# Score banks, row transposition and unit placement in layer A of a two-layer attention kernel

### What is the reference?

```python
def attn(x, Wk, bk, Wv, bv, Wf, bf):           # layer A, on layernorm(x)
    Q = split_heads(x, 16)                     # (8, 16, 512, 8)
    K = split_heads(x @ Wk + bk, 16)
    V = split_heads(x @ Wv + bv, 16)           # 32 columns per head
    attn = softmax(Q @ K.T + causal_mask)
    o = merge_heads(attn @ V)
    return x + gelu(o) @ Wf + bf

def ffn(x, w_q, w_k, w_gate, value_experts, output_experts):   # layer F, on layernorm(x)
    q, k = heads(x @ w_q, 8), heads(x @ w_k, 8)                # 64 columns per head
    gates = sigmoid(heads(x @ w_gate, 8))
    gm = one_hot(argmax(gates)) * gates
    values = einsum('bhne,ehdk,bnd->bhnk', gm, value_experts, x)
    out = softmax(q * SCALE @ k.T + causal_mask) @ values
    return einsum('bhne,ehkd,bhnk->bhnd', gm, output_experts, out).sum(axis=1)

x = x + attn(layernorm(x), ...)
x = x + ffn(layernorm(x), ...)
```

### What was edited?

Layer A's scores get a third bank, `ps_m0`, in the first 24 units (`u % 3`), and a fifth in the last 24. Three score units instead of two are made ahead of the last maximum units. The rows of groups 1 to 3 are no longer transposed into a bank of their own but into the last columns of the bank of the score unit of stage 1, `j == 2` (it uses columns 0 to 383); ScalarE waits for that unit and copies the rows before its exponential. Before, the transposition came after the unit `j == 0` of stage 1. Three first maximum units of the next sequence are made ahead of layer F's last weighing instead of two, with the product of its first value tile between them. Some output products and copies are placed at other units.

```diff
@@ -33,6 +33,7 @@
 STAGES = 3
 TILES = (((3, 0),), ((1, 0), (0, 256)), ((2, 0),))
 WIDE = 24
+SCORE_BANKS = {"A": 3, "F": 2}
 EXP_LN = "natural_log_exp_and_others"
 UNITS = {k: GROUPS * STAGES * HG[k] for k in "AF"}
 NST = GROUPS * STAGES
@@ -59,6 +60,7 @@
         ("F", "acc", 0): 1, ("F", "out", 0): 5, ("A", "W", 0): 4}
 BANK.update({(k, "T", g): 0 for k in "AF" for g in range(GROUPS)})
 BANK["F", "T", 0] = 6
+BANK["A", "T", 0] = 2
 BANK.update({("A", "V", t): (6, 2, 0, 3)[t] for t in range(T)})
 
 
@@ -105,14 +107,20 @@
 NEGATE_A, TRANSPOSE_A = 21, 23
 
 
-SCORES_AT = 10
+SCORES_AT, SCORES_FIRST = 10, 3
+
+
+
+BESIDE = ('A',)
+ROWS_WITH = {"A": 2, "F": 0}
 
 
 
 FIRST_IDLE, IDLE = 6, 256
 
 
-VALUE_AT = {2: 0, 3: 1, 5: 2, 7: 3}
+AHEAD = 3
+VALUE_AT = {3: 0, 4: 1, 6: 2, 8: 3}
 
 
 def pre_units(a):
@@ -128,7 +136,7 @@
 OUTPUTS.update({("pre", n): [] for n in range(STAGES * HG["A"])})
 OUTPUTS.update({("A", u): [] for u in range(3 * STAGES * HG["A"])})
 STEPS_AT = [("F", 14 + 5 * m // 4) for m in range(OUTPUTS_F)] + [("pre", n) for n in (2, 5, 8, 11)]
-STEPS_AT += [("A", u) for u in (1, 2, 4, 7, 11, 15, 19, 23, 27, 31)]
+STEPS_AT += [("A", u) for u in (1, 3, 5, 7, 10, 13, 16, 19, 23, 27)]
 for u, step in enumerate(STEPS_AT):
     OUTPUTS[step].append(u)
 
@@ -137,13 +145,13 @@
 PREP = {"q1": 0, "q2": 0, "K": 1, "k0": 1, "k_rest": 2, "k1": 3, "k2": 4}
 
 
-PRODUCTS_AT = {35: T * E - TURN - 1, 39: T * E - TURN}
-LAST_AT = {(36 + n if n else 33): T * E - TURN + n for n in range(TURN)}
+PRODUCTS_AT = {31: T * E - TURN - 1, 39: T * E - TURN}
+LAST_AT = {(35 + n if n else 31): T * E - TURN + n for n in range(TURN)}
 
 
 
 NEXT_AT, NEXT_X_AT = 44, 28
-SUMS_AT = 8
+SUMS_AT = 10
 HOTS_AT = {4: (0,)}
 
 
@@ -263,7 +271,20 @@
 
         def score_bank(k, u):
 
-            return (ps_exp + ps_max)[u % 4] if k == "A" and u >= WIDE else ps_exp[u % 2]
+            if k == "A":
+                return (ps_exp + ps_max + ps_m[0:1])[(u - WIDE) % 5] if u >= WIDE else (ps_exp + ps_m[0:1])[u % 3]
+            return ps_exp[u % 2]
+
+
+        def rows_unit(k, g):
+
+            return ((g - 1) * STAGES + 1) * HG[k] + ROWS_WITH[k]
+
+        def transposed_at(k, g):
+
+            if g == 0 or k not in BESIDE:
+                return ps_m[BANK[(k, "T", g)]], 0
+            return score_bank(k, rows_unit(k, g)), 384
 
 
         parts_d = {n: nc.dram_tensor(f"parts_{n}", (PARTS, DH, HEADS["A"], S), BF16).ap() for n in "qk"}
@@ -620,25 +641,37 @@
                 last.then_inc(max_ready[k].sem, 1)
 
             def maxima_transposed(k, b, g):
-                dst = free(k, "T", g, (t_done[k], b, g + 1))
+                if g == 0 or k not in BESIDE:
+                    if k == "A" and exp_done["F"].count(b - 1, UNITS["F"] - 1):
+                        pe.wait_ge(exp_done["F"].sem, exp_done["F"].count(b - 1, UNITS["F"] - 1))
+                    free(k, "T", g, (t_done[k], b, g + 1))
+                else:
+                    score_bank_free(k, b, rows_unit(k, g))
+                dst, c = transposed_at(k, g)
                 pe.wait_ge(neg_ready[k].sem, neg_ready[k].count(b, g + 1))
                 if k == "A":
-                    nc.tensor.transpose(dst[:].bitcast(BF16)[0:48, 0:P], nm_a[:, g % 2, :], ident_b[:]
+                    nc.tensor.transpose(dst[:].bitcast(BF16)[0:48, 2 * c:2 * c + P], nm_a[:, g % 2, :], ident_b[:]
                                         ).then_inc(t_ready[k].sem, 1)
                 else:
-                    nc.tensor.transpose(dst[0:16, 0:P], nm_f[:, g % 2, :], ident_sb[:]).then_inc(t_ready[k].sem, 1)
-
-            def score_unit(k, b, g, s, j):
-
-                u, h = (g * STAGES + s) * HG[k] + j, g * HG[k] + j
+                    nc.tensor.transpose(dst[0:16, c:c + P], nm_f[:, g % 2, :], ident_sb[:]).then_inc(t_ready[k].sem, 1)
+
+            def score_bank_free(k, b, u):
+
                 if k == "A" and u in (WIDE + 2, WIDE + 3):
                     pe.wait_ge(max_done["A"].sem, max_done["A"].count(b, UNITS["A"]))
-                elif u >= 2:
-                    pe.wait_ge(exp_done[k].sem, exp_done[k].count(b, u - 3 if k == "A" and u >= WIDE + 4 else u - 1))
+                elif k == "A" and u >= WIDE + 4:
+                    pe.wait_ge(exp_done[k].sem, exp_done[k].count(b, u - 4))
+                elif u >= SCORE_BANKS[k]:
+                    pe.wait_ge(exp_done[k].sem, exp_done[k].count(b, u + 1 - SCORE_BANKS[k]))
                 elif k == "A":
                     pe.wait_ge(va.sem, va.count(b, T))
                 else:
-                    pe.wait_ge(chosen.sem, chosen.count(b, choices(T * E - 1 + u)))
+                    pe.wait_ge(chosen.sem, chosen.count(b, choices(min(T * E - 1 + u, T * E))))
+
+            def score_unit(k, b, g, s, j):
+
+                u, h = (g * STAGES + s) * HG[k] + j, g * HG[k] + j
+                score_bank_free(k, b, u)
                 dst = score_bank(k, u)
                 if s == 0:
                     last = score(k, dst[:], h, (KK[k], tile(0)), (Q[k], slice(0, S)), True)
@@ -719,7 +752,7 @@
 
                 n_units = STAGES * HG["A"]
                 for n, (g, m) in enumerate(pre_units(a)):
-                    if a > 0 and n < 2:
+                    if a > 0 and n < AHEAD:
                         continue
                     if m == 0:
                         pe.wait_ge(restacked_a[g].sem, restacked_a[g].count(a, 16 * RESTACK["A"]))
@@ -727,8 +760,8 @@
                         value_a(a, VALUE_AT[n])
                     if g == 2 and m == SCORES_AT:
                         rows_arrived(a, 0)
-                        score_unit("A", a, 0, 0, 0)
-                        score_unit("A", a, 0, 0, 1)
+                        for j in range(SCORES_FIRST):
+                            score_unit("A", a, 0, 0, j)
                     max_unit("A", a, g, m)
                     if a > 0 and g == 2:
                         outputs(a - 1, "pre", m)
@@ -743,7 +776,9 @@
                         n = g * STAGES + s
                         for j in range(HG["A"]):
                             u = n * HG["A"] + j
-                            if u >= 2:
+                            if s == 1 and j == ROWS_WITH["A"] and g + 1 < GROUPS:
+                                maxima_transposed("A", a, g + 1)
+                            if u >= SCORES_FIRST:
                                 score_unit("A", a, g, s, j)
                             if u in LATE:
                                 if LATE[u] == 0:
@@ -753,8 +788,6 @@
                                 outputs(a - 1, "A", u)
                             elif u in PRODUCTS_AT:
                                 product(a - 1, PRODUCTS_AT[u])
-                            if s == 1 and j == 0 and g + 1 < GROUPS:
-                                maxima_transposed("A", a, g + 1)
                         if n > 0:
                             weigh("A", a, n - 1)
                 product(a - 1, T * E - TURN + 1)
@@ -792,8 +825,9 @@
                         if n > 0:
                             weigh("F", f, n - 1)
                 if f + 1 < B:
-                    value_a(f + 1, 0)
-                    for g, m in pre_units(f + 1)[:2]:
+                    for n, (g, m) in enumerate(pre_units(f + 1)[:AHEAD]):
+                        if n == 2:
+                            value_a(f + 1, 0)
                         if m == 0:
                             pe.wait_ge(restacked_a[g].sem, restacked_a[g].count(f + 1, 16 * RESTACK["A"]))
                         max_unit("A", f + 1, g, m)
@@ -884,14 +918,17 @@
                 copy(part(4), rest).then_inc(k2.sem, 1)
 
             def maxima(k, b, g):
-                act.wait_ge(t_ready[k].sem, t_ready[k].count(b, g + 1))
-                src = ps_m[BANK[(k, "T", g)]]
+                if g == 0 or k not in BESIDE:
+                    act.wait_ge(t_ready[k].sem, t_ready[k].count(b, g + 1))
+                else:
+                    act.wait_ge(s_ready[k].sem, s_ready[k].count(b, rows_unit(k, g) + 1))
+                src, c = transposed_at(k, g)
                 if mrow[k][g % 2].count(b, 16 * MROWS[k] * (g // 2)):
                     act.wait_ge(mrow[k][g % 2].sem, mrow[k][g % 2].count(b, 16 * MROWS[k] * (g // 2)))
                 if k == "A":
-                    copy(mt_a[:, g % 2, :], src[:].bitcast(BF16)[0:48, 0:P]).then_inc(t_done[k].sem, 1)
+                    copy(mt_a[:, g % 2, :], src[:].bitcast(BF16)[0:48, 2 * c:2 * c + P]).then_inc(t_done[k].sem, 1)
                 else:
-                    copy(mt_f[:, g % 2, :], src[0:16, 0:P]).then_inc(t_done[k].sem, 1)
+                    copy(mt_f[:, g % 2, :], src[0:16, c:c + P]).then_inc(t_done[k].sem, 1)
 
             def repeat_hots(f, p):
 
@@ -974,8 +1011,8 @@
                 n_units = STAGES * HG[k]
                 for g, m in pre_units(b) if k == "A" else ():
                     if g == 2 and m == SCORES_AT:
-                        weights(k, b, 0, 0)
-                        weights(k, b, 0, 1)
```

(8 more changed lines are left out.)

### Where does the old version spend its time?

One profiled execution on the slowest core, in us unless ns is written; L12 is line 12 of the kernel. 1 busy time (PEld: TensorE's weight loads), 2 busy tenths in 40 slices (PEclk: granted clock), 3 DMA queues, 4 the chain that ended last, 5 costly groups with the idle time before them and its releaser, 6 DMA issues.

```text
span 1226.4 us, 20153 instructions
## 1 busy us (share of the span) xinstructions
PE 1130.3 (92%) x5846; PEld 644.6 (53%) x5846; DVE 862.7 (70%) x2715; ACT 941.2 (77%) x2639; POOL 364.0 (30%) x460
## 2 busy tenths in 40 slices
PE   5989998999989999899989999899998999989998
PEld 3536753376434764357543675347643575435743
DVE  5735867678765878569676687767876597856844
ACT  3985898858986789867997589876898578986751
POOL 1024314432234223252233421442232432323310
PEclk9999999999999999999999999999999999999999
DMA  5311232022210233003320123202231033300220
GB/s 192 72 69 48 50 108 64 5 61 69 83 53 4 71 87 98 11 3 79 106 71 11 47 51 106 64 5 62 78 88 38 4 79 89 87 3 26 56 71 9
DMA packets 43647, 72.75 MB, mean 59 GB/s; under 512 B 9664, under 2 KB 25408, under 8 KB 43216
## 3 DMA queue, kind: packets, MB, share of 16 engines
q1 hardware_dynamic: 42142, 66.95, 20.3%
q10 hardware_dynamic: 1394, 4.50, 1.4%
HBM read 45.34 MB, written 8.80 MB: 44 GB/s over the span
## 4 chain that ended last, share of the span: by engine, by line
PE 64%; ACT 15%; DVE 12%; issue 5%; DMA 2%; POOL 1%; SPq 1%; ACTq 0%; DVEq 0%; POOLq 0%
PE ps_m L698 15%; PE ps_o L678 10%; ACT masked L919 7%; ACT pt L970 6%; PE ps_max L587 5%; PE ps_exp L587 4%; DVE masked L1310 4%; PE ps_m L496 3%; PE ps_exp L589 3%; PE ps_exp L496 3%; PE ps_m L498 3%; PE ps_m L497 3%; PE ps_exp L498 2%; PE ps_max L814 2%; PE ps_exp L497 2%
## 5 line engine op out<-in xcount | busy, mean ns | idle before, releaser
L1310 DVE CUSTOM_DVE_ANT_0 masked<-ps_max,mask 128x512 f32<-128x512 f32 (+3 forms) x768 | 350.1, 487 | 169.5 <-PE ps_max L587 101.2
L919 ACT ACTIVATE masked<-masked,low 128x512 f32<-128x512 f32 (+3 forms) x768 | 423.1, 554 | 52.4 <-DVE low L1310 50.8
L1177 POOL TENSOR_SCALAR_AFFINE_SELECT pt<-pt 128x512 f32<-128x512 f32 (+2 forms) x192 | 143.6, 748 | 556.1 <-ACT pt L970 556.1
L970 ACT ACTIVATE pt<-ps_exp 128x384 f32<-128x384 f32 (+1 forms) x480 | 237.4, 517 | 75.7 <-PE ps_exp L587 48.3
L678 PE MATMUL ps_o<-pt,val 128*32 128x128 f32 (+6 forms) x1536 | 178.7, 445 | 6.8 <-POOL pt L1177 6.8
L698 PE MATMUL ps_m<-at,oe_sb 128*128 128x512 f32 x300 | 154.3, 601 | 1.9 <-DVE at L1361 1.8
L919 ACT ACTIVATION_READ_ACCUMULATOR masked<-masked,low 128x1 f32 x768 | 147.2, 192 | 0.0
L587 PE MATMUL ps_max<-s2k,s1q 72*128 72x512 bf16 (+3 forms) x512 | 121.7, 304 | 21.3 <-DVE low L1310 14.0
L1361 DVE TENSOR_TENSOR at<-osb,hots 128x512 f32<-128x512 f32 x150 | 103.2, 689 | 29.8 <-PE ps_m L698 29.8
L587 PE MATMUL ps_exp<-s1q,s2k 75*128 75x384 bf16 (+3 forms) x384 | 90.7, 304 | 30.8 <-ACT pt L970 30.5
L678 PEld LDWEIGHTS ps_o<-pt,val 128*32 128x32 f32 (+1 forms) x1536 | 51.7, 117 | 106.8 <-issue 75.2
(11 more groups left out here) (188 smaller groups left out, 2019.4 us busy)
## 6 DMA issues: line engine op xcount, KB each, us to landing
hots<-hot_d SPq DMA_DIRECT2D x48, 256.0 KB, 4.8
s1q<-parts_q SPq DMA_DIRECT2D x96, 96.0 KB
s2k<-parts_k SPq DMA_DIRECT2D x93, 96.0 KB
s1q<-pt SPq DMA_DIRECT2D x64, 128.0 KB, 2.3
s1k<-pt SPq DMA_DIRECT2D x64, 128.0 KB, 2.3
hots<-hot_d ACTq DMA_DIRECT2D x16, 256.0 KB, 4.8
parts_q<-pt SPq DMA_DIRECT2D x24, 128.0 KB, 2.3
parts_k<-pt SPq DMA_DIRECT2D x24, 128.0 KB, 3.9
```

Of the source, the lines that this page charges most:

```text
L919: last = nc.scalar.activation(e, e, ACT.Exp, bias=low[:, g % 2, c:c + 1], scale=-1.0, accum_out=den[:, g % 2, c:c + 1])
L970: nc.scalar.activation(pt[:, (n % 2) * 4 + j, 0:c1 - c0], score_bank(k, u)[:, c0:c1], ACT.Exp).then_inc(exp_done[k].sem, 1)
L1177: nc.gpsimd.affine_select(out=v, in_=v, compare_op=ALU.is_ge, fill=0.0, base=0, pattern=[[0, HG[k]], [0, m], [1, P]], channel_multiplier=- ...
L1310: last = v.tensor_tensor_reduce(out=masked[:, u % JUNK, c0:c0 + w], in0=src[:, c0:c0 + w], in1=mask[:, S - w:S], scale=-1.0, scalar=POS, o ...
```

### How fast was the old version?

| | before |
|---|---|
| median of 3 runs | 1226.84 us |
| profiled execution, its own time | 1228.14 us |
| its span | 1226.4 us |
| TensorE (PE) busy | 1130.3 us, 92% |
| ScalarE (ACT) busy | 941.2 us, 77% |
| VectorE (DVE) busy | 862.7 us, 70% |
| GpSimd (POOL) busy | 364.0 us, 30% |
| chain that ended last | PE 64%, ACT 15%, DVE 12%, issue 5%, DMA 2% |

### What was expected?

TensorE was taken to bound most of the kernel, alternating waits with ScalarE in layer A's first half. 12 us there, with small gains from the rest, made 13 to 14 us together: 1213 us, range 1202 to 1227 us.

### Did it help?

New time over old: 0.9699, so faster.

The kernel after takes 1190.03 us (median of 4 runs, 1189.0 to 1192.64); the kernel before took 1226.47 us in the same comparison. The ratio is 0.9699, 95% interval 0.9686 to 0.9711: 36.4 us less, 3.0%. The forecast was 1213 us with 1202 to 1227 us as its range, so the direction was right and the gain was nearly three times what was forecast.

A forecast was written before the change was run, and what follows sets the result against it.

The forecast's parts named there:

- PE and ACT take turns waiting: First half of layer A: neither engine is full; PE waits 3.7 us for exponentials, ACT 6.0 us for scores.
- a third bank removes part of it: First half of layer A: PE gets one score further before waiting, ACT finds scores ready; about 12 us gained.
- The 6.0 us of waits for scores: Layer A: ACT's waits for scores while PE catches up with products and a weighing.
- a window of 20 us: 490 to 510 us, layer A's first half: ACT idle 0.89 + 1.63 = 2.5 us.
- 60 per cent: Share of ACT's idle time in layer A's first half expected to go: 1.5 us a sequence, 12 us.
- the ceiling of 20 us: Most the third bank could gain in layer A's first half: ACT's 2.5 us idle times eight sequences.
- one output product moved into the first half fills a gap: Layer A: one output product less in the second half, one more in a first-half gap; no separate size given.
- the fifth bank alone brings little: Second half of layer A: PE is already busy 9.30 of 10 us, so this bank alone gains little.
- the early third maximum hides a few tenths: Change from layer F to A: a third maximum unit made early should hide a few tenths.
- The way to the other side: Layer A's rows, copied two units later, could make PE wait and the kernel slower; slower by over 0.3%: chance 0.08.
- the slow case of the prediction: Layer A: three row waits of about 1 us a sequence against 1 us gained: 16 us more, 1243 us.

### Why the kernel is 3% faster, and where the prediction was wrong

**The main cause.** Two stretches of layer A matter here. "The first half" runs from the logarithm of the third group's denominators to that of the fourth, with the last maximum units between the scores; "the second half" runs from there to the table load ahead of the GELU. In the first half PE made scores into two PSUM banks and ACT emptied them with exponentials. With so little between them each waited for the other in turn: ACT was idle 3.1 us of 21.7 us in each of the eight sequences, while PE was in output products and weighings, and PE had gaps of 3.7 us. A third bank, with three scores in place of two made early and the rows transposed beside a score, and the rest as before, took the kernel from 1226.5 to 1199.1 us, 27.4 us of the 36.4. With the rows moved in this way but two banks kept, the kernel took 1225.8 us beside 1228.5 us for the kernel before on that chip, so the rows are worth 1 to 3 us of this and the bank some 25 us. With the bank the stretch takes 18.2 us, in which ACT is busy 18.0 us: it is as short as ACT's own work allows. Per sequence the bank and the rows bring 3.5 us there (2.9 us of idle time and one exponential that now lies ahead of the stretch) and 0.4 us in the second half (why there was not isolated), and cost 0.5 us, because the third score's exponential now stands ahead of the last maxima: 3.4 x 8 = 27 us. The Trainium skill, page "Perfetto Trace Analysis", section "Optimization Strategy", says that a gap which repeats on the engine that should be saturated can mean too little SBUF or PSUM for the next tile. The trace agrees: ACT's gap fell from 3.1 to 0.2 us.

**That PE and ACT take turns waiting, and that a third bank removes part of it: right.** Both the place and the mechanism held. PE's waits for exponentials in that stretch fell from 3.7 to 0.5 us, and ACT's waits for scores from 3.0 us to none. The 6.0 us of waits for scores that the prediction named for ACT were those of the whole layer; the other 3.0 us lay in the second half, where PE was the busy one (13.3 of 14.0 us).

**The size of it: wrong, and this is the step that failed.** The prediction took ACT's idle time in a window of 20 us, 2.5 us, and then supposed that only 60 per cent of it, 1.5 us a sequence or 12 us in all, would go. Two terms were too small. The window did not match the stretch: it began 4.1 us ahead of it and ended 5.9 us before its end, and cut at the logarithms the idle time is 3.1 us. And nearly all of it went, 2.9 us, not 60 per cent. The 40 per cent were held back for waits of the products and the interleaved maximum units, and no row had shown such a wait for ACT in that stretch; its listed waits, 3.0 of the 3.1 us, were for scores alone. The 27.4 us measured for the bank with its rows even lie above the ceiling of 20 us that was drawn from the window, and above 3.1 x 8 = 25 us, since an exponential also moved out of the stretch and the second half gained. In place of 12 us for the bank and 1 to 2 us for all the rest, the runs gave 27.4 us for the bank with its rows, 4.7 us for the early maximum and 4.4 us for the places, 36.5 us in all.

**That one output product moved into the first half fills a gap: right, but it was left without a price.** A product takes 0.86 us of PE (its two matmuls start 0.43 us apart). Out of the second half, where PE is the one that is full, it took 0.9 us; in the first half, where ACT is, it cost 0.1 us. Beside the third bank the new places brought 1194.4 - 1190.0 = 4.4 us, and as the only change 12.7 us, of which 0.6 us a sequence came in the first half. The two parts overlap: the bank and the places close some of the same gaps, so their gains alone, 27.4 and 12.7 us, add up to 40.1 us, while both together bring 27.4 + 4.4 = 31.8 us.

**That the fifth bank alone brings little: right.** With four banks in the second half the kernel took 1189.5 us. The 1.3 us a sequence that this half lost (14.06 to 12.77 us) came from the moved product, 0.9 us, and with the third bank, 0.4 us.

**That the early third maximum hides a few tenths: right in kind, too small in the sum.** The sum left it 1 to 2 us, 0.1 to 0.25 us a sequence. The unit was made ahead of layer F's last weighing at no cost (the stretch around the change of layers stayed at 86.2 us) and left the third group's maxima 0.6 us shorter, between the logarithms of the second and third group: 4.7 us in all, with the small placements that went with it. What the prediction did not see is that the third early score costs 0.5 us in the same stretch, so that there the kernel after shows almost no change (11.58 and 11.45 us).

**The way to the other side, that the rows come late: it exists, but is small.** In the slow case of the prediction PE waited about 1 us for the rows three times a sequence. After the change one weight load in every second half waits for these rows while the products ahead of it still run (0.6 us in six sequences, 0.8 and 1.8 us in the others), and in one of eight sequences PE does stand still for 1.1 us. That is one real stall in 24 turns between groups, not 24.

### What carries over to other kernels?

Where two engines pass tiles through two buffers and both show regular gaps in the same stretch, price a third buffer by the whole idle time of the fuller engine, cut at marks that frame exactly that stretch, and discount it only for waits that the trace lists for that engine. Here that gives 25 us for the 27.4 us measured. In this kernel a buffer more helped only where the engines took turns; in the half where one engine was already full, moving work out of it was what counted, and the room for it was where the other engine set the pace. Two cures for the same gap did not add up.

### What did the runs show of the hardware?

The rows are the negated log-sums of a group of heads, which the next group's score products read. They go from ACT's copy to the query stack by three transfers, and their time to land is not the same each time. Waits of PE for these rows in the second half of the kernel after, in the third sequence and then in the fourth:

```profile
PEld ps_max L608 <- DMA s1q<-mt_a: 0.6, 1, 0.6
```

```profile
PEld ps_max L608 <- DMA s1q<-mt_a: 1.8, 1, 1.8
...
PE ps_max L608 <- DMA s1q<-mt_a: 1.1, 1, 1.1
```

The three transfers landed 1.6 to 1.7 us after their issue in the third sequence and 1.7 to 3.0 us in the fourth, with the same kernel code. Part of the delay shows at the issue: the second of the three took 1.76 us on the queue in the fourth sequence and 0.59 us in the third. It is no trait of the kernel after alone. In the kernel before, the transfers of the same turn of the fourth sequence took 1.7 to 2.6 us, against 1.6 to 1.7 us in the third, and this is where its one wait for the rows, the 0.6 us of a weight load, comes from; PE itself did not stand still.

What differs is the slack. First scores of the last group in the third sequence, before and then after:

```profile
378.48 0.60 PE L587 MATMUL ps_exp<-s1q,s2k 75*128 75x512 bf16 x2
```

```profile
364.21 0.60 PE L608 MATMUL ps_max<-s1q,s2k 75*128 75x512 bf16 x2
```

The last transfer had landed at 377.1 us before and at 364.1 us after, so the slack fell from 1.4 us to 0.1 us. A late landing therefore shows as 1.1 us of idle PE and as a second half of 13.94 us in place of 12.77. What slowed the transfers in that sequence was not tried.
